# Attention epilogue moved into the next block, and exp split from two calls to four

**Profiler page.** One profiled execution on the slowest core, in us unless ns is written; L12 is line 12 of the kernel. 1 busy time (PEld: TensorE's weight loads), 2 busy tenths in 40 slices (PEclk: granted clock), 3 DMA queues, 4 the chain that ended last, 5 costly groups with the idle time before them and its releaser, 6 DMA issues.

```text
span 1938.0 us, 14261 instructions; the slowest of 8 cores (1928.2 to 1938.0 us)
## 1 busy us (share of the span) xinstructions
PE 1117.4 (58%) x5320; PEld 524.9 (27%) x5320; DVE 533.8 (28%) x1138; ACT 431.8 (22%) x340; POOL 17.2 (1%) x36
## 2 busy tenths in 40 slices
PE   0010584495388359438736933973693317776938
PEld 0000232242243234224323412432342203332413
DVE  0777311121121122112112211211221125553414
ACT  0222014303411430440242044024204401111000
POOL 0000000000000000000000000000000000000000
PEclk9975795697589569659857965985795558888969
DMA  7665122004002200400310130020010040423464
GB/s 154 163 162 141 33 44 44 1 0 87 1 1 47 40 0 11 77 0 1 65 22 1 22 65 1 1 44 1 1 22 0 0 87 1 87 44 65 132 139 142
DMA packets 78870, 94.35 MB, mean 49 GB/s; under 512 B 68305, under 2 KB 68434, under 8 KB 72530
## 3 DMA queue, kind: packets, MB, share of 16 engines
q0 software_dynamic: 4608, 41.95, 11.7%
q1 hardware_dynamic: 70738, 34.72, 7.3%
q10 hardware_dynamic: 3456, 16.78, 3.3%
HBM read 110.21 MB, written 8.39 MB: 61 GB/s over the span
## 4 chain that ended last, share of the span: by engine, by line
PE 55%; ACT 19%; DVE 11%; DMA 9%; issue 5%; ACTq 0%; DVEq 0%; SPq 0%; POOLq 0%
PE pr_ps L282 28%; ACT tbuf L379 10%; ACT ebuf L387 9%; PE o_ps L416 7%; PE pr_ps L577 6%; PE s_ps L368 6%; PE pr_ps L514 6%; DVE fl_dve L137 3%; DMA xn_fm<-xn_tm 3%; DMA wfb<-wo 2%; DVE absw L481 2%; DMA wfb<-wf 2%; DVE stats L194 1%; DVE stats L195 1%; PE s_ps L492 1%
## 5 line engine op out<-in xcount | busy, mean ns | idle before, releaser
L282 PE MATMUL pr_ps<-xn_fm,wsl 128*128 128x512 bf16 x2048 | 448.2, 382 | 206.2 <-DMA xn_fm<-xn_tm 104.7
L379 ACT ACTIVATE tbuf<-s_ps 128x1536 f32<-128x1536 f32 x128 | 185.7, 1451 | 886.0 <-PE s_ps L368 883.1
L282 PEld LDWEIGHTS pr_ps<-xn_fm,wsl 128*128 128x128 bf16 x2048 | 201.1, 98 | 449.8 <-issue 213.0
L368 PE MATMUL s_ps<-q_fm,k_fm 128*128 128x512 bf16 x384 | 164.5, 559 | 220.2 <-ACT tbuf L379 208.4
L416 PE MATMUL o_ps<-v_aug,ebuf 128*128 128x129 bf16 x1152 | 128.4, 312 | 210.0 <-DVE fl_dve L137 210.0
L416 PEld LDWEIGHTS o_ps<-v_aug,ebuf 128*128 128x128 bf16 x1152 | 121.8, 148 | 238.1 <-issue 238.1
L387 ACT ACTIVATE ebuf<-tbuf 128x3072 bf16<-128x3072 f32 x64 | 176.8, 2762 | 5.9
L394 DVE TENSOR_TENSOR ebuf<-ebuf,tri 128x128 bf16<-128x128 bf16 x128 | 28.1, 219 | 507.9 <-ACT fl_act L144 507.9
L577 PE MATMUL pr_ps<-wfb,o_fm 128*128 128x512 bf16 x512 | 116.3, 392 | 47.5 <-DMA wfb<-wo 47.5
L368 PEld LDWEIGHTS s_ps<-q_fm,k_fm 128*128 128x128 bf16 x384 | 35.3, 114 | 325.6 <-issue 321.8
L514 PE MATMUL pr_ps<-wfb,xn_fm 128*128 128x512 bf16 x512 | 114.4, 387 | 0.0
(11 more groups left out here) (43 smaller groups left out, 403.9 us busy)
## 6 DMA issues: line engine op xcount, KB each, us to landing
xbuf<-xs ACTq DMA_DIRECT2D x8, 1024.0 KB, 7.0
wsl<-wk POOLq DMA_DIRECT2D x8, 1024.0 KB, 8.3
wsl<-wv POOLq DMA_DIRECT2D x8, 1024.0 KB, 8.3
wqsl<-wq POOLq DMA_DIRECT2D x8, 1024.0 KB, 8.8
xbuf<-xs SPq DMA_DIRECT2D x8, 1024.0 KB, 6.9
wfb<-wf POOLq DMA_DIRECT2D x4, 2048.0 KB, 14.3
wfb<-wo POOLq DMA_DIRECT2D x4, 2048.0 KB, 14.8
xr<-xs ACTq DMA_DIRECT2D x16, 512.0 KB, 4.8
```

What stands on the lines that cost most here:

```text
L282: e.matmul(pr_ps[:, pb * 512:pb * 512 + 512], w(dk), r(dk), start=(dk == 0), stop=(dk == 15)),
L368: op("tensor", lambda e, e3=e3, kc=kc, h=h, qB=qB: e.matmul(s_ps[:, e3 * 512:e3 * 512 + 512], k_fm[:, h, kc * 128:kc * 128 + 128], q_fm[:, ...
L379: op("scalar", lambda e, hb=b % 2: e.activation(tbuf[:, hb * 1536:hb * 1536 + 1536], s_ps[:, 0:1536], AF.Tanh, scale=float(SCALE / CAP)), ...
```

**Old kernel.**

| what | before |
|---|---|
| timed runs, median (lowest to highest) | 2024.52 us (1943.48 to 2042.76) |
| profiled execution, its own time | 1939.58 us |
| its span on the slowest core | 1938.0 us |
| TensorE matmul (PE) busy | 1117.4 us, 58% |
| VectorE (DVE) busy | 533.8 us, 28% |
| ScalarE (ACT) busy | 431.8 us, 22% |
| mean granted TensorE clock, core 0 to 7 | 0.767 to 0.771 |
| chain that ended last, by engine | PE 55%, ACT 19%, DVE 11%, DMA 9%, issue 5% |

**Computes.**

```python
xn = _layernorm(x, axis=-1)
q, k, v = (proj(Wq), proj(Wk), proj(Wv))            # 16 heads x 128
scores = einsum('bhsd,bhtd->bhst', q, k) * SCALE
scores = SOFTCAP * tanh(scores / SOFTCAP)            # SOFTCAP = 30
allowed = (j <= i) & (i - j < WINDOW)                # WINDOW = 1024
p = softmax(where(allowed, scores, min))
s = einsum('bhst,bhtd->bhsd', p, v) -> (b, s, 2048) @ Wo.T
bw = where(weight >= 0, 1, -1) * mean(abs(weight), axis=1)
g = silu(xn @ bw.T + bias)
return x + s * g
```

**Change tried.** Four things change. The masks, the matmuls with v and the normalisation of a block (`epi_masks`, `epi_pv`) are put into the next block of the same head group: the masks at its start, the matmuls with v between its second and third batch of scores, and the transposes (`epi_tp`) behind its fourth. The last block of a group has its epilogue behind it as before. Exp runs after every batch over 1,536 columns instead of after every second over 3,072. `tbuf` shrinks from two halves to one, so each tanh follows the exp before it. The first exp of a block waits for the previous block's matmuls with v and its masks (`e_hist`, `msk_prev`); waits on the layer norm's counters ahead of each tanh are dropped.

```diff
-    tbuf = carve("tbuf", [128, 3072], F32, 41984)
+    tbuf = carve("tbuf", [128, 1536], F32, 41984)
...
+    def epi_masks(st):
+        W("vector", "ac", st["exp_fence"])
...
+    def epi_pv(st):
...
+    def epi_tp(st):
...
...
+        pend = None
         for h in range(2):
             ha = 2 * g + h
             for qB in range(2):
                 lq0 = 4 * qB
+                if pend is not None:
+                    epi_masks(pend)
+                    e_hist = val("mm") + 4
                 for b in range(4):
+                    if b == 2 and pend is not None:
+                        epi_pv(pend)
                     W("tensor", "ac", s_hist)
                     for e3 in range(3):
...
                     W("scalar", "mm", val("mm"))
-                    W("scalar", "sq", p0_sq_f)
-                    W("scalar", "vv", p0_vv_f)
-                    W("scalar", "vs", p0_vs_f)
                     W("scalar", "ac", val("ac"))
-                    op("scalar", lambda e, hb=b % 2: e.activation(
-                        tbuf[:, hb * 1536:hb * 1536 + 1536], s_ps[:, 0:1536], AF.Tanh,
-                        scale=float(SCALE / CAP)), "ac")
+                    op("scalar", lambda e: e.activation(tbuf[:], s_ps[:, 0:1536], AF.Tanh,
+                                                        scale=float(SCALE / CAP)), "ac")
                     s_hist = val("ac")
-                    if b % 2 == 1:
+                    if b == 0:
                         W("scalar", "mm", e_hist)
                         W("scalar", "ev", msk_prev)
-                        W("scalar", "ac", s_hist)
-                        op("scalar", lambda e, pr=b // 2: e.activation(
-                            ebuf[:, 6 * pr:6 * pr + 6, :], tbuf[:, 0:3072],
-                            AF.Exp, scale=float(CAP)), "ac")
+                    W("scalar", "ac", s_hist)
+                    op("scalar", lambda e, b=b: e.activation(ebuf[:, 3 * b:3 * b + 3, :], tbuf[:],
+                                                             AF.Exp, scale=float(CAP)), "ac")
                 flush_act("ac")
                 exp_fence = val("ac")
...
+                if pend is not None:
+                    epi_tp(pend)
+                pend = {"h": h, "ha": ha, "qB": qB, "lq0": lq0,
+                        "exp_fence": exp_fence, "vt_grp": vt_grp}
+        epi_masks(pend)
+        epi_pv(pend)
+        epi_tp(pend)
```

More of the change, by code:

```diff
@@ L262, in build_nc @@
     flush_act("sq")
-    p0_sq_f, p0_vv_f, p0_vs_f = val("sq"), val("vv"), val("vs")
     pr_hist = [0, 0]
@@ L303, in build_nc @@
         op("sync", lambda e: e.dma_start(out=dt_["d_xn"], in_=xn_fm[:]), "st", 16)
+    def epi_masks(st):
+        nonlocal msk_prev
+        W("vector", "ac", st["exp_fence"])
+        for j in range(4):
+            op("vector", lambda e, j=j: e.tensor_tensor(
+                ebuf[:, j, j * 128:j * 128 + 128], ebuf[:, j, j * 128:j * 128 + 128],
+                tri[:, 0:128], ALU.mult), "ev")
+            op("vector", lambda e, j=j: e.tensor_tensor(
+                ebuf[:, j + 8, j * 128:j * 128 + 128], ebuf[:, j + 8, j * 128:j * 128 + 128],
+                tri[:, 128:256], ALU.mult), "ev")
+        flush_dve("ev")
+        st["msk_done"] = val("ev")
+        msk_prev = st["msk_done"]
+        if dump and st["ha"] == 0 and st["qB"] == 0:
+            W("sync", "ev", st["msk_done"])
+            op("sync", lambda e: e.dma_start(out=dt_["d_e"], in_=ebuf[:]), "st", 16)
+            W("tensor", "st", val("st"))
@@ new lines, in epi_pv @@
+    def epi_pv(st):
+        nonlocal e_hist
+        h, lq0 = st["h"], st["lq0"]
+        W("tensor", "vt", st["vt_grp"])
+        W("tensor", "ac", st["exp_fence"])
+        W("tensor", "ev", st["msk_done"])
+        for pair in range(2):
+            W("tensor", "ev", o_hist[pair])
+            for j in (2 * pair, 2 * pair + 1):
+                off = pair * 512 + (j % 2) * 256
+                for m in range(9):
+                    kc = lq0 + j + m
+                    op("tensor", lambda e, j=j, m=m, kc=kc, h=h, off=off: e.matmul(
+                        o_ps[:, off:off + 129],
+                        ebuf[:, j + m, j * 128:j * 128 + 128],
+                        v_aug[:, kc, h * 144:h * 144 + 129],
+                        start=(m == 0), stop=(m == 8)),
+                       "mm" if (m == 8 and j % 2 == 1) else None)
+            m_pv = val("mm")
+            W("vector", "mm", m_pv)
+            W("vector", "ev", o_hist[pair])
+            for j in (2 * pair, 2 * pair + 1):
+                off = pair * 512 + (j % 2) * 256
+                op("vector", lambda e, j=j, off=off: e.reciprocal(
+                    rcol[:, j], o_ps[:, off + 128:off + 129]), "vv")
+            W("vector", "vv", val("vv"))
+            for j in (2 * pair, 2 * pair + 1):
+                off = pair * 512 + (j % 2) * 256
+                op("vector", lambda e, j=j, off=off: e.tensor_scalar(
+                    o_nm[:, j, :], o_ps[:, off:off + 128], rcol[:, j], None, ALU.mult),
+                   "ev" if j % 2 == 1 else None)
+            o_hist[pair] = val("ev")
+        flush_dve("ev")
+        e_hist = val("mm")
+        if dump and st["ha"] == 0 and st["qB"] == 0:
+            W("sync", "ev", val("ev"))
+            op("sync", lambda e: e.dma_start(out=dt_["d_onm"], in_=o_nm[:]), "st", 16)
+            W("vector", "st", val("st"))
@@ new lines, in epi_tp @@
+    def epi_tp(st):
+        nonlocal t_hist
+        ha, qB = st["ha"], st["qB"]
+        W("tensor", "ev", val("ev"))
+        W("tensor", "ev", t_hist)
+        for j in range(4):
+            op("tensor", lambda e, j=j: e.transpose(
+                t_ps[:, j * 128:j * 128 + 128], o_nm[:, j, :], ident[:]),
+               "mm" if j == 3 else None)
+        W("vector", "mm", val("mm"))
+        op("vector", lambda e, ha=ha, qB=qB: e.tensor_copy(
+            o_fm[:, ha, qB * 512:qB * 512 + 512], t_ps[:]), "ev")
+        t_hist = val("ev")
@@ L363, in build_nc @@
                 lq0 = 4 * qB
+                if pend is not None:
+                    epi_masks(pend)
+                    e_hist = val("mm") + 4
                 for b in range(4):
+                    if b == 2 and pend is not None:
+                        epi_pv(pend)
+                        assert val("mm") == e_hist, (val("mm"), e_hist)
                     W("tensor", "ac", s_hist)
```

**Estimate beforehand.** Attention was taken as bound by ScalarE's tanh and exp and TensorE's scores running strictly in turn, plus a tail per block; 161 us from eight groups and 14 us from the clock, 1939.6 - 175, gave 1765 us, range 1725 to 1825.

**After the run.** Run time went down by 8.5%.

The changed kernel takes 1772.7 us (median of 9 executions), the kernel before 1939.59 us (median of 10). The ratio is 0.9149, with a 95% interval of 0.9130 to 0.9167: 8.5% less time. The first median of before, 2024.52 us, came from three executions of which two were slow; in slow executions the cores of one die show a lower granted clock (0.717 to 0.725 against 0.787 to 0.789 in one of the changed kernel, 1909.37 us), and the ratio leaves them out.

What follows compares the result with a forecast made beforehand.

Steps and rivals of the forecast that it cites:

- one sum with the moved epilogue: Attention block to block: flush, four tanh, three exposed score groups, second matmul, first and last half exp, small gaps: 18.3 us.
- The exposed matmuls with v: In each block with a predecessor, the first exp must still await the second matmul, counted at 4.07 us.
- the attention term: Attention of a head group: 75.6 us from its first tanh against 95.8 before; eight groups save 161 us.
- the higher clock in the matmuls with v: Second matmul follows scores without a pause, so part should run at higher clock: perhaps 0.6 us in 24 blocks, 14 us.
- the 0.6 us allowed: Perhaps 0.6 us saved on the second matmul in each of 24 blocks, by the higher clock.
- the 1.42 us allowed: ScalarE's exp, split from 2762 ns into two halves: about 1.42 us each, with a small fixed part.
- 5.0 were allowed: Three exposed score groups with their handovers in a block's chain: 5.0 us of the 18.3 us.
- the projections were taken as unchanged: Projections, at granted clock 1.00 for 69 us in each of eight groups, add no term to the 1765 us sum.
- its way to no gain: Denser attention brings the projections' granted clock to 0.75: 23 us a group come back, time ends at 1950 us.

**Why the prediction was right, and where 8 us went.**

Predicted were 1765 us, in a range of 1725 to 1825; measured 1772.7 us, against 1939.59 before (ratio 0.9149, 0.9130 to 0.9167).

**The main cause: the chain lost the tail of each block.** Before, each of the 32 blocks ended in a tail, 8.29 us up to the next block's scores, without any tanh or exp: flush, masks, 36 matmuls with v, normalisation, transposes. After, in 24 blocks, masks, normalisation and transposes run beside the next block's tanh, exp and scores, and a block takes 17.4 to 18.1 us from its first tanh to the next block's, instead of 24.16. With the moved epilogue alone, exp left as it was, the kernel took 1776.87 us, 164 us less than before: almost the whole 167 us.

**The split of exp.** The prediction put it into one sum with the moved epilogue and never gave its own worth. With the split alone the kernel took 1864.37 us, 76 us less than before: in the block looked at, one exp of 1.48 us is left of two of 2.76 in the chain, for one more batch of scores. On top of the moved epilogue it brought 4 us, which the intervals can't tell from nothing. Two things nearly cancel there: attention got 1.5 us a group shorter (75.37 us with the moved epilogue alone, 73.87 with both), 12 us in eight, and the late starts of the projections told of below, which the moved epilogue alone doesn't have, gave 10.5 us back. That it is 12 us and not 76 has its cause in the blocks: both parts fill the same idle time of ScalarE, and the split puts the first exp, which must await the matmuls with v, ahead of the second tanh, which need not. The Trainium skill (Perfetto Trace Analysis, Optimizing Scalar/DVE Operations) says that where ScalarE isn't saturated but causes bubbles elsewhere, "breaking up instructions may allow work to be completed sooner". The trace agrees for the split alone (76 us); beside the moved epilogue the same split made attention 12 us shorter.

**The exposed matmuls with v.** The prediction had a block's first exp still await the matmuls with v of the block before, and that was right: exp has 127.1 us of idle time before it, most of it ended by these matmuls. With a buffer of its own for the first exp, which takes this wait away from it, the kernel took 1693.77 us, 79 us less.

**The size of the attention term was right.** Predicted were 20.1 us a group and 14 us in all for the higher clock in the matmuls with v, together 175 us; attention fell by 21.96 us a group, 175.7 us in eight. The matmuls with v took 3.45, 3.06 and 2.73 us in the three blocks of one group instead of 4.07, a little better than the 0.6 us allowed; each half exp took 1.48 us, a little worse than the 1.42 us allowed, and in the block shown the three exposed batches of scores with their hand-overs took 5.31 us where 5.0 were allowed. That the sum came so close is partly luck, since these small misses offset each other.

**The step that failed: the projections were taken as unchanged.** The prediction's sum changed nothing outside attention, and its way to no gain was a lower clock all through the projections, which didn't come: a stretch of 60 us still has granted clock 1.00. What came was smaller: behind the last block of a group the matmuls with v, the transposes and the first 2.9 us of projections ran at 0.50, and the second `k_fm` cast, VectorE's copy of the second projection tile, came 8.35 to 8.45 us after the last `o_fm` copy instead of 6.9. Seven group ends gave 10.5 us back, which is why the span fell by 166 us and not by 175. With eight unread matmuls in TensorE's wait ahead of those matmuls with v, the kernel took 1752.79 us, and that cast came at 6.9 us again; it is 20 us less and not 10.5, since the matmuls with v ahead of the projections ran at the higher clock for a part too (2.2 to 3.35 us instead of 4.06). The Trainium skill (TensorE: Matmul & The Clock Gate, Part 1: The HAM clock gate) says that the slow clock is the default state and that activity releases it; that run agrees: in the group looked at, the granted clock was 1.00 behind 3.2 us of extra matmuls.

What stays open is why at the group ends of the kernel before the clock rose within the same 4 us of matmuls with v (0.57 in their second half, against 0.50 in the changed kernel), though TensorE had idled longer ahead of them (6.56 us against 4.86). With the moved epilogue alone, too, all seven starts were fast, behind 6.14 us of idle time at the end looked at. With the split alone five group ends started fast and two slow, in one execution, so a burst of this length sometimes lifts the clock and sometimes doesn't; no run here isolates what decides.

**What to carry to other kernels.**

When an in-order chain of engines has a tail behind each block, moving that tail into the next block is worth about its length less what the next block must still await; the price is set by the buffer that both blocks share, and doubling the part of it that is written first can be worth nearly half as much again (79 us on top of 167). Parts of a change that fill the same idle time don't add up (76 and 164 us alone, 167 together): measure each alone before crediting it. And when a stage gets shorter, look at the granted clock in the first microseconds of the stage behind it.

**What the runs showed of the hardware.**

- Work that nobody reads made the kernel faster: 64 extra matmuls, put where TensorE waited, took the kernel from 1772.7 to 1752.79 us, since the 36 matmuls with v behind them fell from 4.06 us to between 2.2 and 3.35 and the first projections ran at 1.00 instead of 0.50.
- Cutting an exp of 3,072 columns in two cost 2 x 1483 - 2762 = 204 ns of ScalarE time; with the cut alone the kernel still got 76 us faster.
- The trace's releaser can be wrong where a wait ends close to other work: with a buffer of its own for the first exp, 1.52 us of idle time ahead of the second exp are put down to VectorE's `o_nm`, which exp doesn't wait for; the matmuls with v, for which it does, ended just before.
